# Convolved tiles spread over seven slots, and a state product in three f32r passes

## What was changed

The order of the projected tiles is new: convolved tiles come one or two in each of the slots 0 to 6, and B and C in slots 3 and 4. SiLU of the lower half of x and of B and C runs in slot 6, that of the upper half of x in slot 7, and the raw gates' in slot 6. The state product, one f32 product behind the y product, becomes three f32r products at the end of the slot; so B by token and the decayed x are split into hi and lo: B by VectorE, the decayed x by ScalarE (hi) and GpSimd (lo). The decayed x has one buffer in place of two. VectorE updates the state behind `y_low` and not between the two parts of `finish_y`. The sum of squares multiplies by one column of ones, not 128, and its halves are added in place.

```diff
-SLOT_TILES = ("xg", "xg", "xx", "xx", "xx", "BCg", "ggg", "gg")
+SLOT_TILES = ("xg", "xg", "xg", "xB", "Cg", "xxg", "xxg", "gg")
...
-                pe.matmul(sq_ps, sqs[:], ones, start=True, stop=True).then_inc(sq_mm, 1)
+                pe.matmul(sq_ps, sqs[:], one, start=True, stop=True).then_inc(sq_mm, 1)
...
-                pe.wait_ge(x_silu, 3 * sl.s + 3)
+                pe.wait_ge(x_silu, 3 * sl.s + (2 if sl.k == 0 else 3))
...
                 last.then_inc(y_mm, 1)
+
+            def state_product(sl):
                 if leaves(sl):
-                    pe.wait_ge(xdtd_up, n_leave(sl) + 1)
-                    pe.wait_ge(btok_up, sl.s * U + sl.k // 2 + 1)
+                    pe.wait_ge(xd_lo, n_leave(sl) + 1)
+                    pe.wait_ge(b_lo, sl.s * U + sl.k // 2 + 1)
                     if sl.q0 > 0:
                         pe.wait_ge(st_up, n_leave(sl))
-                    pe.matmul(st_ps[:], btok[:, sl.k // 2 % 2], xdtd[:, r], start=True, stop=True).then_inc(st_mm, 1)
+                    c = sl.k // 2 % 2
+                    split3(st_ps[:], lambda _: bhi[:, c], lambda _: blo[:, c], lambda _: xdhi[:], lambda _: xdlo[:],
+                           1, True, True).then_inc(st_mm, 1)
...
                             stage(sl.at(-1))
+                if sl.cur:
+                    state_product(sl)
...
                 act.activation(yhi[:], v, ACT.Copy).then_inc(y_hi, 1)
-                act.wait_ge(sq_part, START + sl.n())
+                if sl.q0 > 0:
+                    if sl.k % 2 == 1:
+                        act.wait_ge(sq_half, 2 * (sl.s * U + sl.k // 2) + 1)
+                    else:
+                        act.wait_ge(sq_sum, sl.s * U + sl.k // 2)
                 act.activation(ysq[:], v, ACT.Square).then_inc(y_sq, 1)
+
+            def decayed_hi(sl):
+                act.wait_ge(xdtd_up, n_leave(sl) + 1)
+                act.wait_ge(st_mm, n_leave(sl))
+                act.activation(xdhi[:], xdtd[:], ACT.Copy).then_inc(xd_hi, 1)
...
                 if sl.prev:
                     gated(sl.at(-1))
+                if sl.cur and leaves(sl):
+                    decayed_hi(sl)
...
+            def decayed_lo(sl):
+                pool.wait_ge(xd_hi, n_leave(sl) + 1)
+                pool.tensor_tensor(xdlo[:], xdtd[:], xdhi[:].bitcast(F32), ALU.subtract).then_inc(xd_lo, 1)
...
                 if sl.prev:
                     squares(sl.at(-1))
+                if sl.cur and leaves(sl):
+                    decayed_lo(sl)
                 feed_forward(sl, ffn_norm_root, None, None)
                 split_w(sl.at(1), slice(1 if w_first else 0, None))
...
                 dve.tensor_tensor(v, y_ps[:].rearrange("p (j t) -> p j t", j=HT), v, ALU.add).then_inc(y_sum, 1)
-                if leaves(sl):
-                    update_state(sl)
                 dve.wait_ge(y_sum, sl.n() + 1)
...
-                dve.tensor_copy(btok[:, sl.k // 2 % 2], btok_ps).then_inc(btok_up, 1)
+                c = sl.k // 2 % 2
+                dve.tensor_copy(bhi[:, c], btok_ps).then_inc(b_hi, 1)
+                dve.wait_ge(b_hi, sl.s * U + sl.k // 2 + 1)
+                dve.tensor_tensor(blo[:, c], btok_ps, bhi[:, c].bitcast(F32), ALU.subtract).then_inc(b_lo, 1)
...
-                conv = sl.tiles() if sl.k < X_SILU_SLOT else range(0)
+                conv = [j for j in sl.tiles() if IS_CONV[j]]
...
                     y_low(sl.at(-1))
+                    if leaves(sl.at(-1)):
+                        update_state(sl.at(-1))
```

More of the change, by code:

```diff
@@ L44 @@
 X_SILU_SLOT = 6
+CONVS = [t for t in TILES if t != "g"]
+CONV_TILE = [{"x": CONVS[:n].count("x"), "B": XT, "C": XT + 1}[t] for n, t in enumerate(CONVS)]
+LAST_LOW_X, LAST_BC = CONV_TILE.index(HT - 1), CONV_TILE.index(XT + 1)
 RAW_GATES = TILES[:FIRST_TILE[X_SILU_SLOT]].count("g")
@@ L92, in build @@
         xdt = sb("xdt", [P, 2, HC])
-        xdtd = sb("xdtd", [P, 2, HC])
+        xdtd = sb("xdtd", [P, HC])
+        xdhi = sb("xdhi", [P, HC], F32R)
+        xdlo = sb("xdlo", [P, HC], F32R)
         state = sb("state", [P, 2, HC])
-        btok = sb("btok", [P, 2, P])
+        bhi = sb("bhi", [P, 2, P], F32R)
+        blo = sb("blo", [P, 2, P], F32R)
         dend = sb("dend", [P, 2, HH])
@@ L101, in build @@
         sqs = sb("sqs", [P, P])
-        sq2 = sb("sq2", [P, 2, P])
         ms, rstd = sb("ms", [P, 1]), sb("rstd", [P, 1])
         mhalf = sb("mhalf", [P, U])
-        const = sb("const", [P, 3 * P + 1])
-        ident, tri, ones, a_col = (const[:, 0:P], const[:, P:2 * P], const[:, 2 * P:3 * P],
-                                   const[:, 3 * P:3 * P + 1])
+        const = sb("const", [P, 2 * P + 2])
+        ident, tri, one, a_col = (const[:, 0:P], const[:, P:2 * P], const[:, 2 * P:2 * P + 1],
+                                  const[:, 2 * P + 1:2 * P + 2])
         dtb = sb("dtb", [P, 1])
@@ L147, in build @@
         input_ps = (st_ps, out_ps, y_ps, xT_ps)
-        scores_ps, btok_ps, sq_ps = misc_ps[:, 0:P], misc_ps[:, P:2 * P], xT_ps[:, 0:P]
+        scores_ps, btok_ps, sq_ps = misc_ps[:, 0:P], misc_ps[:, P:2 * P], xT_ps[:, 0:1]
         const_ld, wdt_ld, scale_ld = sem("const_ld"), sem("wdt_ld"), sem("scale_ld")
@@ L169, in build @@
         o_hi, o_lo = sem("o_hi"), sem("o_lo")
-        x_tr, scores_mm, btok_up, xdt_up, xdtd_up = (sem("x_tr"), sem("scores_mm"), sem("btok_up"),
-                                                     sem("xdt_up"), sem("xdtd_up"))
+        x_tr, scores_mm, xdt_up, xdtd_up = sem("x_tr"), sem("scores_mm"), sem("xdt_up"), sem("xdtd_up")
+        b_hi, b_lo, xd_hi, xd_lo = sem("b_hi"), sem("b_lo"), sem("xd_hi"), sem("xd_lo")
         seg_masked, seg_exp, cdec_exp, dend_arg, dend_exp, cend_up, seg_up, cdec_up = (
@@ L501, in prepare @@
                         pe.wait_ge(seg_up, sl.n())
-                        pe.wait_ge(btok_up, sl.s * U + u)
+                        pe.wait_ge(b_lo, sl.s * U + u)
                     pe.transpose(btok_ps, bc[p][:, 0, tok], ident)
@@ L617, in leave_projection @@
                 p, c = 1 - sl.par, KIND_INDEX[j]
+                if IS_CONV[j]:
+                    c = CONV_TILE[c]
                 act.wait_ge(proj_mm, PT * (sl.s + 1) + j + 1)
@@ L642, in leave_projection, with silu_low_x, silu_high_x @@
                                    ACT.Copy if c < RAW_GATES else ACT.Silu).then_inc(gate_up, 1)
-            def silu_x(sl):
+            def silu_low_x(sl):
                 p = 1 - sl.par
[L647 to L650, removed]
+                act.wait_ge(taps, last_tap(sl.s + 1, LAST_LOW_X))
+                v = xs[p][:, 0:HT]
+                act.activation(v, v, ACT.Silu).then_inc(x_silu, 1)
+                act.wait_ge(taps, last_tap(sl.s + 1, LAST_BC))
+                act.activation(bc[p][:], bc[p][:], ACT.Silu).then_inc(x_silu, 1)
+            def silu_high_x(sl):
+                v = xs[1 - sl.par][:, HT:XT]
                 act.wait_ge(taps, last_tap(sl.s + 1, CONV - 1))
-                act.activation(bc[p][:], bc[p][:], ACT.Silu).then_inc(x_silu, 1)
+                act.activation(v, v, ACT.Silu).then_inc(x_silu, 1)
             def silu_gate(sl):
@@ L733, in slot @@
                     split_o(sl, range(sl.k * HT, sl.k * HT + 2))
-                early = min(1, len(now)) if sl.k < X_SILU_SLOT and sl.next and sl.q0 >= 0 else 0
+                early = min(1, len(now)) if sl.k <= X_SILU_SLOT and sl.next and sl.q0 >= 0 else 0
                 if early:
@@ L738, in slot @@
                     decays(sl.at(1))
+                if sl.proj and sl.k == SLOTS - 1:
+                    silu_high_x(sl)
                 for i in range(RING):
@@ L744, in slot @@
                     if i == 1 and sl.proj and sl.k == X_SILU_SLOT:
-                        silu_x(sl)
+                        silu_low_x(sl)
                 if sl.cur and sl.k < 2:
                     split_o(sl, range(sl.k * HT + 2, (sl.k + 1) * HT))
-                if sl.proj and sl.k == SLOTS - 1:
+                if sl.proj and sl.k == X_SILU_SLOT:
                     silu_gate(sl)
@@ L814, in decayed @@
                 pool.wait_ge(dend_exp, n_leave(sl) + 1)
-                if sl.q0 >= 2:
-                    pool.wait_ge(st_mm, n_leave(sl) - 1 if sl.k >= 2 else LEAVE * sl.s)
-                pool.tensor_tensor(heads(xdtd[:, r]), heads(xdt[:, r]), dend[:, r].unsqueeze(2).to_broadcast([P, HH, HD]),
+                if sl.q0 > 0:
+                    pool.wait_ge(xd_lo, n_leave(sl))
+                pool.tensor_tensor(heads(xdtd[:]), heads(xdt[:, r]), dend[:, r].unsqueeze(2).to_broadcast([P, HH, HD]),
                                    ALU.mult).then_inc(xdtd_up, 1)
+            def decayed_lo(sl):
+                pool.wait_ge(xd_hi, n_leave(sl) + 1)
+                pool.tensor_tensor(xdlo[:], xdtd[:], xdhi[:].bitcast(F32), ALU.subtract).then_inc(xd_lo, 1)
             def squares(sl):
@@ L827, in squares @@
                 pool.wait_ge(y_sq, START + sl.n() + 1)
```

(24 more changed lines are left out.)

## What the kernel has to compute

```
gate, xBC, dt = split(hidden @ in_proj_w.T)
x, B, C = split(silu(conv4(xBC) + conv_b))            # 4 taps along the tokens
dt = clip(softplus(dt + dt_bias)); cs = cumsum(dt * A)  # in a chunk; A = -(1..128)
y  = (C B^T * exp(segment sums)) @ (x * dt)           # inside the chunk
y += exp(cs) * (C @ state)                            # from the chunks before
state = state * exp(cs_end) + B^T @ (exp(cs_end - cs) * x * dt)
y  = (y + x * D) * silu(gate)
out = (y * rsqrt(mean(y^2 over a group) + eps) * norm_w) @ out_proj_w.T
```

## Where the time went without the edit

| | before |
|---|---|
| time, median of 3 (lowest, highest) | 1673.34 us (1671.0, 1675.28) |
| profiled execution: own time, span | 1675.7 us, 1673.9 us |
| granted TensorE clock, mean | 0.991 of full |
| TensorE (PE) busy | 1617.3 us, 97% |
| VectorE (DVE) busy | 1375.5 us, 82% |
| ScalarE (ACT) busy | 1175.2 us, 70% |
| GpSimd (POOL) busy | 1043.5 us, 62% |
| chain of waits, by engine | PE 66%, DVE 14%, ACT 10%, issue 5% |
| DMA | 191.08 MB, mean 114 GB/s |

### Its profile

How to read it: one execution, slowest core, us unless ns; L and a number is a source line. 1 busy time by engine, 2 the same in 40 slices (tenths; PEclk the granted TensorE clock), 3 DMA queues, 4 the chain that set the end, 5 groups by cost and what they waited for, 6 DMA issues and landing times.

```text
span 1673.9 us, 28691 instructions
## 1 busy us (share of the span) xinstructions
PE 1617.3 (97%) x9812; PEld 1285.2 (77%) x9812; DVE 1375.5 (82%) x1973; ACT 1175.2 (70%) x2339; POOL 1043.5 (62%) x1039
## 2 busy tenths in 40 slices
PE   6979999999999999999999999999999999999887
PEld 5757878787787878777787877878777787877676
DVE  6679696988969698895978969697896969789596
ACT  4676867768686776767677686867768686776751
POOL 2357675766757576675667666576766657666542
PEclk9999999999999999999999999999999999999999
DMA  3753333434333333433434243333333334333221
GB/s 119 192 126 114 109 112 107 126 104 132 114 103 113 112 120 108 135 107 129 133 104 139 89 130 106 104 133 104 132 96 122 115 102 134 104 117 109 85 89 38
DMA packets 104718, 191.08 MB, mean 114 GB/s; under 512 B 28544, under 2 KB 31744, under 8 KB 104064
## 3 DMA queue, kind: packets, MB, share of 16 engines
q1 hardware_dynamic: 104576, 189.26, 35.4%
HBM read 183.45 MB, written 5.77 MB: 113 GB/s over the span
## 4 chain that ended last, share of the span: by engine, by line
PE 66%; DVE 14%; ACT 10%; issue 5%; POOL 2%; DMA 2%; SPq 1%; DVEq 0%; ACTq 0%; POOLq 0%
PE proj_ps L398 34%; PE out_ps L398 16%; PE y_ps L521 5%; DVE olo L1039 5%; PE y_ps L526 4%; ACT seg L685 4%; PE st_ps L534 3%; PE xT_ps L497 2%; ACT ohi L698 1%; DVE xs L993 1%; PE xT_ps L484 1%; ACT ysq L666 1%; DVE cdec L1068 1%; DVE seg L1082 1%; DVE xs L1012 1%
## 5 line engine op out<-in xcount | busy, mean ns | idle before, releaser
L768 POOL TENSOR_TENSOR wlo<-wraw,whi 128x512 fp32r<-128x512 f32 x288 | 368.7, 1299 | 202.0 <-ACT whi L608 201.8
L398 PE MATMUL proj_ps<-hThi,whi 128*128 128x512 f32 x1152 | 465.0, 404 | 15.3 <-POOL wlo L768 10.5
L398 PE MATMUL proj_ps<-hThi,wlo 128*128 128x512 f32 x1152 | 452.6, 393 | 0.0
L398 PE MATMUL proj_ps<-hTlo,whi 128*128 128x512 f32 x1152 | 451.0, 391 | 0.0
L685 ACT ACTIVATE seg<-seg,dtcs 128x128 f32<-128x128 f32 x1024 | 313.0, 390 | 94.1 <-POOL seg L800 94.1
L828 POOL TENSOR_TENSOR sq<-ysq 128x256 f32<-128x256 f32 x128 | 115.2, 900 | 323.3 <-ACT ysq L666 323.3
L993 DVE SCALAR_TENSOR_TENSOR xs<-proj_ps,par,xs 128x511 f32<-128x511 f32 (+2 forms) x384 | 286.5, 746 | 21.1 <-ACT xs L635 11.9
L398 PEld LDWEIGHTS proj_ps<-hThi,whi 128*128 128x128 f32 x1152 | 218.1, 189 | 59.3 <-POOL wlo L768 12.0
L398 PEld LDWEIGHTS proj_ps<-hThi,wlo 128*128 128x128 f32 x1152 | 217.6, 189 | 47.9
L398 PEld LDWEIGHTS proj_ps<-hTlo,whi 128*128 128x128 f32 x1152 | 218.4, 190 | 43.1 <-issue 0.7
L398 PE MATMUL out_ps<-ohi,yhi 128*128 128x512 f32 x512 | 226.5, 442 | 2.4 <-issue 1.1
(11 more groups left out here) (149 smaller groups left out, 2821.7 us busy)
## 6 DMA issues: line engine op xcount, KB each, us to landing
wraw<-in_w SPq DMA_DIRECT2D x288, 256.0 KB, 2.9
csb<-cs_scratch SPq DMA_DIRECT2D x128, 512.0 KB, 4.3
oraw<-in_ow SPq DMA_DIRECT2D x128, 256.0 KB, 2.7
out<-acc SPq DMA_DIRECT2D x8, 256.0 KB, 2.0
acc<-in_x SPq DMA_DIRECT2D x4, 256.0 KB, 3.5
acc<-in_x SPq DMA_DIRECT2D x1, 1024.0 KB, 7.5
hT_scratch<-ohi SPq DMA_DIRECT2D x1, 1024.0 KB, 5.0
hT_scratch<-olo SPq DMA_DIRECT2D x1, 1024.0 KB, 7.0
```

The lines of the kernel that those rows point to most:

```text
L398: last = pe.matmul(out, a(kt), m(kt), start=start and kt == 0 and i == 0, stop=stop and kt == n_k - 1 and i == 2)
L768: pool.tensor_tensor(wlo[:, j % RING], wraw[:, j % RING], whi[:, j % RING].bitcast(F32), ALU.subtract).then_inc(w_lo, 1)
```

## A guess before measuring

The prediction took TensorE to bound the kernel: 1673 - 35 (state product) - 10 (sum of squares) + 17 (opened wait) = 1645 us, then 1642 as some VectorE lag goes; 8 in 10 between 1620 and 1668.

## Timing with the edit

The edit cost 7.7% of the run time.

| | after | before, same runs |
|---|---|---|
| time, median of 4 (lowest, highest) | 1803.49 us (1802.64, 1805.26) | 1673.41 us (1671.0, 1675.28) |
| ratio | 1.0771, 95% interval 1.0759 to 1.0784 | |
| profiled execution: own time, span | 1802.64 us, 1800.8 us | 1675.7 us, 1673.9 us |
| TensorE idle (span less busy) | 155.5 us | 56.6 us |

The kernel is 130 us slower. First the page after: busy time, granted clock in 40 slices, chain of waits by engine.

The account below looks back on a forecast made before the run.

Parts of the forecast that it names:

- TensorE bounds the kernel: Whole kernel: TensorE is busy 1617.3 of 1673.9 us, so time falls by work taken off it, less waits opened there.
- The state product was to save 0.37 us: On TensorE, three f32r products of 0.69 us replace two f32 passes of 1.06 us, 96 times: 35 us saved.
- One column of ones in place of 128: TensorE's sum of squares writes one column, estimated to save 0.15 us each, 64 times: 10 us.
- the product's cover: Without the state product ahead of it, the sum of squares waits about 1.06 us longer for GpSimd, 16 times: 17 us.
- Later slots should be spared: Slots after the uncovered wait should see no added wait, because VectorE gets one convolution, not two, in slots 2 and 4.
- VectorE's relief: Some of the VectorE lag that holds TensorE up was to go, taking the forecast from 1645 to 1642 us.
- All three engines have room on average: ScalarE's copy (629 ns), GpSimd's subtraction (1299 ns), 96 times each, and a short VectorE one were to fit without added time.
- The strongest way to a slower kernel: ScalarE and GpSimd's loop outlasts TensorE's slot by half of 1.93 us, 96 times: about 1720 us; slower overall: 0.10.

## Afterwards

### Why the prediction was wrong

The prediction was 1642 us, range 1620 to 1668; the kernel took 1803.49, and 1673.41 before. The main cause: the f32r state product needs its operands split, and that work went to ScalarE and GpSimd around slots 0 and 1, in which ScalarE and VectorE already split the output weights; what comes late there stops TensorE in slots 0 and 2. The product part alone (old order of tiles) took 1771.68 us, 97 us more; the old product merely moved to the slot's end took 1689.07, 14 us more. So about 83 us came with the splits and the small edits that went in with them (one column of ones, sums in place, one buffer for the decayed x, the later state update), none of which ran alone. The order of tiles alone took 1677.22, 3 us more, but with the product it made the loss 130. Slot times below are means of the middle 14 of 16 steps, each of 8 slots.

Point by point:

- "TensorE bounds the kernel; the time falls by what the change takes off it, less the waits that it opens." The frame was right; the waits were left nearly uncounted. TensorE's idle time rose from 56.6 to 155.5 us.
- The state product was to save 0.37 us, 96 times, 35 us. Three f32r passes do take 0.69 us and the two f32 passes took 1.06; but the first f32r pass behind an f32 product ends 0.2 us later, and the moved product left that to the output projection. So the exchange was worth 0.16 us and not 0.37. Slot 3, which has no wait, gained 0.14 us (from 11.64 to 11.50), 13 us if all 96 had done so.
- One column of ones in place of 128 was to save 0.15 us, 64 times. Slot 6, which has a sum of squares and no state product, took 11.33 us before and after: nothing was saved.
- The sum of squares of slot 2 was to lose the product's cover, 17 us. True as far as it went: the product moved without splits cost 14 us, and the wait grew from 0.6 to 1.6 us.
- "Later slots should be spared", since VectorE gets fewer convolutions there. Mostly so: slots 3, 5 and 6 had no loss, slot 4 lost 0.24 us. The 3 us that VectorE's relief was to give did not come: with the order of tiles alone the wait in slot 2 fell from 0.6 to 0.4 us, and the kernel took 3 us more.
- "All three engines have room on average." This step failed. The average (70% and 62% busy) says nothing of a chain through four engines. In slot 0, ScalarE's new copy stood ahead of the output-weight splits and waited 4.1 us for GpSimd's decayed x, with everything behind it. GpSimd in turn was late because the new order puts the SiLU of the upper half of x ahead of the weight splits in slot 7. With the copy in slot 0 moved behind the first output-weight splits the kernel took 1759.62 us, 44 us less, and slot 0 was back from 14.96 to 11.41 us.
- In slot 1 the new GpSimd subtraction and the weight splits behind it ran beside VectorE's output-weight splits, and the first pair of those took 3.45 us and not 1.41. Leaving the subtraction out as well took the time to 1719.78 us, 40 us less again: 1.45 us a step in slot 2, whose chain came 1.2 us earlier out of VectorE's slot 1, 0.75 in slot 7 and 0.38 in slot 4.
- The half clock was not in the sum. After most of TensorE's long waits of slots 0 and 2 the granted clock fell to 1.2 GHz for 3.4 us; 80 us more than before ran so, an estimated 40 us of TensorE's time. How much of that the kernel's time felt is not shown: with the output projection ahead of the sum of squares 66 us ran so and not 114, and the kernel took 1801.21 us all the same.
- The strongest way to a slower kernel was named as a copy and a subtraction (1.93 us) ahead of GpSimd's splits, 1720 us if half of that came through in 96 slots. The two instructions were the right ones, and the chance of a slower kernel (0.10) was too low. The mechanism was not a loop too long in every slot: the loss stood in two slots, 3.64 and 3.16 us of 8.03 us a step.

One more reading that fell: putting the output projection ahead of the sum of squares, to cover TensorE's two waits, took 1801.21 us, 2 us less than the changed kernel. The waits moved to the weight splits and to the output sum. Where TensorE stands still is where the lateness comes out, not where it is made.

Open: of the 45 us left between 1719.78 us and the kernel before, the product's place explains 14. The other 31 us (ScalarE's 0.62 us copies, the split of B on VectorE, the SiLU in slot 7, the half clock that still follows slot 2) were not taken apart.

### What to carry to other kernels

An engine that is 62% busy on average can still have no room in the slot where work is added: follow the new instruction's inputs and what stands behind it in program order, slot by slot, before costing it at nothing. A copy that waits for another engine delays everything queued behind it, so place it behind the work that others wait for; here one such place was worth 44 us. Before paying splits to make a product cheaper, take the saving from the ends of the neighbours on both sides and not from the product's own rows: 0.37 us on paper was 0.16 us in the slot.

### What the runs showed of the hardware

VectorE's output-weight split reads two SBUF tiles and takes 742 ns at its fastest and 1816 ns at its slowest in the changed kernel (shortest, median, longest in the row below); undisturbed by GpSimd it was 746 ns in the mean of 45, and in the mean of 65 that ran for over four fifths of their time beside a GpSimd instruction 1582 ns.

```profile
L1075 DVE SCALAR_TENSOR_TENSOR olo<-oraw,par,ohi x128: 742/1141/1816, 90.7 to 1712.8; 128x512 fp32r<-128x512 f32 x128
```

The Trainium skill's page "SBUF — State Buffer" states, under "SBUF: two separate sides", that VectorE and GpSimd share a port pair by an exclusive lock, which a VectorE operation with two SBUF inputs and a GpSimd operation that reads SBUF both want. The rows agree: the split slowed from 746 to 1582 ns, and the taps of the convolution, which read one input from PSUM, keep their mean of 746 ns in both kernels, though 308 of 384 in the changed one ran for over four fifths of their time beside a GpSimd instruction.

A wait of TensorE can cost more than its length. In the changed kernel, 11 of the 14 waits of 2.4 to 2.6 us at the sum of squares in slot 0 and 10 of the 12 waits of 3.0 us in slot 2 came with a stretch of 3.4 us or more at 1.2 GHz. With the copy moved and the subtraction left out, 8 of 15 waits of 1.8 to 2.0 us did. With the product moved unsplit, none of 15 waits of up to 1.6 us did.
